# Running the grouped-query attention stage in the same program as the three stages before it, with its context read in split form

## The diff under test

l2 joins the program of l0, mlp and l1; the barrier and the clearing of semaphores between l1 and l2 go, and l1 no longer waits for its last store. All buffers of l2 get fixed places in SBUF (`L2_AT`). The first work of l2 is put inside the last bodies of l1: in the body of batch 5 the loads and splits of Wq, Wk and Wv; in that of batch 6 the load of x, mask, Wo and the split context, and Wo's split; in that of batch 7 the transposes of x and the q and k of steps 0 and 1; in the last body their way through DRAM. l2 no longer transposes the context: it reads the split one that l0 wrote, 1 MB into `cTk` for k and the same 1 MB again into `cTv` for v, in place of 0.5 MB of plain context. The PSUM bank of the transposed outputs of step 3 (`("BT", 3)`) moves from 0 to 2. Two of l1's bodies leave its loop and are written out.

```diff
+    if SPLIT:
+        T_BANK.update({("BT", 3): 2})
...
-    cT = al.sb("cT", [P, 2, KC, S], F32R)
+    if SPLIT:
+        cTk, cTv = al.sb("cTk", [P, 2, KC, S], F32R), al.sb("cTv", [P, 2, KC, S], F32R)
+    else:
+        cT = cTk = cTv = al.sb("cT", [P, 2, KC, S], F32R)
...
+    def sync_head(sp, n):
+        if n == NB - 3:
+            for j in range(3):
+                load_weight(sp, j)
+        elif n == NB - 2:
+            sp.wait_ge(prev.sem["out_st"], 16)
+            sp.dma_start(xin[:], rows_of(x_in, 0)).then_inc(sem["x_in"], 16)
+            load_mask(sp, 0)
+            sp.wait_ge(sem["w_lo"], KC)
+            load_weight(sp, 3)
+            sp.wait_ge(sem["w_lo"], 3 * KC)
+            split_context(sp, "c_in", cTk, 0)
+        elif n == NB:
+            for g in range(2):
+                stack_step(sp, 0, 0, None, False, g)
...
+    def stack_step(sp, v, vf, vb, B, g):
...                                            # the body of the loop over g, as before, and at its end:
+        if SPLIT and g == 0 and nxt(v):
+            sp.wait_ge(sem["pe_qk"], vf * STEPS + 1)
+            split_context(sp, "c_in", cTk, vf + 1)
...
+            if SPLIT and F:
+                if v == 0:
+                    sp.wait_ge(prev.sem["pe_O"], NB * TT)
+                else:
+                    sp.wait_ge(sem["pe_T"], ahead(v, u))
+                split_context(sp, "cv_in", cTv, vf)
+                if v == 0:
+                    for r, rsrc, w in late:
+                        sp.dma_start(rows[r][:], A[rsrc].partition_broadcast(P)).then_inc(sem["row_in"], 16)
...
+    def tensor_head(pe, place):
+        if place == "x":
+            pe.wait_ge(prev.sem["dve_G"], NB * 2)
+            turn(pe, -1, 0, "x", xsrc, 0)
+        elif place == ("qk", 0):
+            pe.wait_ge(sem["dve_T"], TT)
+            pe.wait_ge(sem["w_lo"], 2 * KC)
+            pe.wait_ge(sem["c_in"], 16)
+            qk_product(pe, 0, 0, 1)
+        else:
+            pe.wait_ge(sem["dve_e"], 1)
+            qk_product(pe, 1, 0, 1)
...                                            # body of l2 on TensorE
-                        pe.wait_ge(sem["dve_T"], ahead(v, u) - (2 if v else 0))
+                        pe.wait_ge(sem["dve_T"], ahead(v, u) - ((2 if back(v - 1) else 1) if SPLIT and v else 2 if v else 0))
...
-            if N:
-                turn(v, u, "c", csrc, vf + 1)
+            if N and not SPLIT:
+                turn(pe, v, u, "c", csrc, vf + 1)
...                                            # l1, on TensorE
+            final = ahead_of(vf) == NB - 1
+            if final:
+                ph.then.tensor_head(pe, "x")
             if F:
                 for t in range(TT):
+                    if final and t == 1:
+                        ph.then.tensor_head(pe, ("qk", 0))
...
+            if final:
+                ph.then.tensor_head(pe, ("qk", 1))
...                                            # l1, end of the stage on SyncE
-        sp.wait_ge(sem["out_st"], 16 * NB)
...
-        first.then, mlp.then = mlp, single
-        run(first, mlp, single)
-        run(attention_phase(nc, c, A, l2, places("l2", {})))
+        third = attention_phase(nc, c, A, l2, places("l2", L2_AT, SMALL), single)
+        first.then, mlp.then, single.then = mlp, single, third
+        run(first, mlp, single, third)
         run(attention_phase(nc, c, A, l3, places("l3", {})))
```

More of the change, by code:

```diff
@@ L258, in items @@
             return [(k, t) for k in lead if k in ("x", "c") for t in range(TT)]
-        has = {"y": outp(v), "O": outp(v), "BT": back(v), "V": front(v), "x": nxt(v), "c": nxt(v)}
+        has = {"y": outp(v), "O": outp(v), "BT": back(v), "V": front(v), "x": nxt(v), "c": nxt(v) and not SPLIT}
         out = [k for k in T_BANK if has[k[0]]]
@@ new lines, in stack_step @@
+    def stack_step(sp, v, vf, vb, B, g):
+        par = g % 2
+        sp.wait_ge(sem["act_e"], (vf * STEPS + g) + 1)
+        sp.wait_ge(sem["dve_e"], (vf * STEPS + g) + 1)
+        scr = c["scr"][g]
+        sp.dma_start(scr[:, 0:NE, :], E[:, par].bitcast(F32)).then_inc(e_written[par], 16)
+        if GQA and g == 0:
+            filled = vf * (16 * n_reads)
+            for gg in range(STEPS):
+                wait(sp, stacked[gg], filled)
+            sp.dma_start(c["scrk"], EK[:].bitcast(F32)).then_inc(sem["ek_w"], 16)
+            sp.wait_ge(sem["ek_w"], vf * 16 + 16)
+        written = (vf * 2 + g // 2) * 16 + 16
+        if B:
+            sp.wait_ge(sem["pe_a"], unit(vb, g, UNITS))
+        sp.wait_ge(e_written[par], written)
+        if not GQA and v == 0 and g == 0:
+            sp.wait_ge(c["mask_stored"], 32)
+        if GQA and v == 0 and g == 0:
+            sp.wait_ge(sem["ones_done"], SETS)
+        if GQA:
+            q = [scr[:, j, :].rearrange("(h d) t -> d h t", d=HD) for j in range(2)]
+            k = [c["scrk"][2 * HD * g:2 * HD * (g + 1), j, :].rearrange("(h d) t -> d h t", d=HD) for j in range(2)]
+            for r, (jq, jk) in enumerate(PAIRS):
+                pr = slice(r * HD, (r + 1) * HD)
+                sp.dma_start(qst[pr, g].bitcast(F32), q[jq]).then_inc(stacked[g], 16)
+                sp.dma_start(kst[pr, g].bitcast(F32), k[jk]).then_inc(stacked[g], 16)
+        else:
+            split = scr.rearrange("(h d) j t -> d h j t", d=HD)
+            sp.dma_start(st[0:HD, g, :, 0, :].bitcast(F32), split[:, :, 0, :]).then_inc(stacked[g], 16)
+            sp.dma_start(st[0:HD, g, :, 1, :].bitcast(F32), split[:, :, 3, :]).then_inc(stacked[g], 16)
+            sp.dma_start(st[HD:2 * HD, g].bitcast(F32), split[:, :, 0:2, :]).then_inc(stacked[g], 16)
+            sp.dma_start(st[2 * HD:3 * HD, g].bitcast(F32), split[:, :, 2:4, :]).then_inc(stacked[g], 16)
+            sp.dma_start(st[3 * HD:3 * HD + 1, g, :, 1, :].bitcast(F32),
+                         L["mask"][bass.ds(vf, 1)].rearrange("b (h t) -> b h t", h=HS)).then_inc(stacked[g], 16)
+        if SPLIT and g == 0 and nxt(v):
+            sp.wait_ge(sem["pe_qk"], vf * STEPS + 1)
+            split_context(sp, "c_in", cTk, vf + 1)
@@ L356, in body @@
                              cT[:].bitcast(F32)).then_inc(sem["c_st"], 16)
-            if GQA and F:
+            if GQA and F and not (SPLIT and v == 0):
                 wait(sp, sem["dve_mask"], vf)
-                sp.dma_start(mask_next[:], A["mask_Bx1xSxS2_ff0"][bass.ds(vf * S, S)].rearrange(
-                    "(t p) k -> p t k", p=P)).then_inc(sem["mask_in"], 16)
+                load_mask(sp, vf)
             for g in range(STEPS):
[L363 to L401, removed]
@@ L402, in body @@
+                if F and not (SPLIT and v == 0 and g < 2):
+                    stack_step(sp, v, vf, vb, B, g)
             if B:
@@ new lines, in high_weights @@
+    def high_weights(act, j):
+        _, _, w, n, scale = wunits[j]
+        if scale is None:
+            act.wait_ge(sem["gate_in"], 16)
+            nc.scalar.activation(gate[:, 1:2], gate[:, 0:1], ACT.Tanh).then_inc(sem["gate_done"], 1)
+            act.wait_ge(sem["gate_done"], 1)
+        if not W_T:
+            act.wait_ge(sem[f"w_in{j % 3}"], 16 * (j // 3 + 1))
+        for k in range(KC):
+            if W_T:
+                act.wait_ge(sem["wT_mm"], j * KC + (k + 1))
+            src = ps[:, 4 + k, :] if W_T else stage_of(j, n)[:, k]
+            if scale is None:
+                nc.scalar.activation(w[:, HI, k], src, ACT.Identity, scale=gate[:, 1:2]).then_inc(sem["w_hi"], 1)
+            else:
+                nc.scalar.activation(w[:, HI, k], src, ACT.Copy, scale=scale).then_inc(sem["w_hi"], 1)
@@ new lines, in high, with high_qk @@
+    def high(act, v, u, kind, dst):
+        for t in range(TT):
+            act.wait_ge(sem["pe_T"], item_no(v, u, (kind, t)) + 1)
+            nc.scalar.activation(dst[:, HI, :, t * P:(t + 1) * P],
+                                 ps[:, t_bank(v, (kind, t)), :].rearrange("p (k s) -> p k s", k=KC),
+                                 ACT.Copy).then_inc(sem["act_hi"], 1)
+    def high_qk(act, vf, g):
+        act.wait_ge(sem["pe_qk"], (vf * STEPS + g) + 1)
+        wait(act, e_written[g % 2], (vf * 2 + g // 2) * 16)
+        kcol = None if L["kcol"] is None else L["kcol"] + (0 if GQA else g)
+        kbias = None if kcol is None else c["cols"][:, kcol:kcol + 1]
+        qbias = None if L["qcol"] is None else c["cols"][:, L["qcol"] + g:L["qcol"] + g + 1]
+        if GQA:
+            if g == 0:
+                wait(act, sem["ek_w"], vf * 16)
+                nc.scalar.activation(EK[:, 0], ps[:, B_QK, S:2 * S], ACT.Identity, bias=kbias)
+            nc.scalar.activation(E[:, g % 2, 0], ps[:, B_QK, 0:S], ACT.Identity, bias=qbias).then_inc(sem["act_e"], 1)
+        elif qbias is None:
+            nc.scalar.activation(E[:, g % 2, 0:4:3, :], ps[:, B_QK, :].rearrange("p (j s) -> p j s", j=2),
+                                 ACT.Copy).then_inc(sem["act_e"], 1)
+        else:
+            nc.scalar.activation(E[:, g % 2, 0], ps[:, B_QK, 0:S], ACT.Identity, bias=qbias)
```

(133 more changed lines are left out.)

211 lines of the change are left out of this document (88 added, 123 removed), and 3 rows, old and new, of the table L2_AT.

## The computation

```python
def L1(h, ctx):                                  # single head, D = 512
    q, k, v = h @ Wq.T, ctx @ Wk.T, ctx @ Wv.T
    probs = softmax(q @ k.T / sqrt(512))         # 256 x 256 for each of 8 batches
    return h + alpha * ((probs @ v) @ Wo.T)

def L2(h, ctx, mask):                            # 32 query heads of 16, 8 key/value heads
    q, k, v = h @ Wq + bq, ctx @ Wk + bk, ctx @ Wv + bv
    attn = softmax(q_heads @ k_heads.T / 4 + mask)
    x = (attn @ v_heads).merge() @ Wo + bo + h
    return (x - mean(x)) * rsqrt(var(x) + 1e-6) * gamma + beta
```

## Baseline

| | |
|---|---|
| time, median of 3 | 1880.07 us |
| time of the profiled execution | 1877.83 us |
| its span | 1876.1 us |
| mean granted clock of TensorE | 0.968 |
| PE busy | 1716.2 us (91%) |
| DVE busy | 1053.8 us (56%) |
| ACT busy | 957.1 us (51%) |
| POOL busy | 290.0 us (15%) |
| DMA | 232.80 MB, mean 124 GB/s |

### Profiler output for the unedited kernel

How to read it: one execution, slowest core, us unless ns; L and a number is a source line. 1 busy time by engine, 2 the same in 40 slices (tenths; PEclk the granted TensorE clock), 3 DMA queues, 4 the chain that set the end, 5 groups by cost and what they waited for, 6 DMA issues and landing times. The chain is left out here.

```text
span 1876.1 us, 34718 instructions
## 1 busy us (share of the span) xinstructions
PE 1716.2 (91%) x11857; PEld 1407.3 (75%) x11857; DVE 1053.8 (56%) x2921; ACT 957.1 (51%) x2475; POOL 290.0 (15%) x256
## 2 busy tenths in 40 slices
PE   4999999989999999999948899999998589999997
PEld 3777777768888888899937777777775477788785
DVE  5666666744422222233337777888876466666654
ACT  3656656554222223223227777777775256655653
POOL 3111111330430310000010001111103321111100
PEclk9999999989999999999968999999999699999999
DMA  6656555644101021133353333444331455555542
GB/s 227 180 179 186 180 179 184 197 158 146 52 17 68 0 99 47 45 138 139 127 163 93 89 83 93 106 112 110 77 74 44 174 166 155 169 159 167 162 136 84
DMA packets 129312, 232.80 MB, mean 124 GB/s; under 512 B 12525, under 2 KB 47818, under 8 KB 127178
## 3 DMA queue, kind: packets, MB, share of 16 engines
q1 hardware_dynamic: 129226, 231.67, 40.5%
HBM read 158.16 MB, written 73.47 MB: 123 GB/s over the span
## 5 line engine op out<-in xcount | busy, mean ns | idle before, releaser
L541 ACT ACTIVATE l_Pb<-ps,l_negmax 128x256 f32<-128x256 f32 x512 | 236.1, 474 | 205.5 <-DVE l_negmax L673 205.5
L650 DVE COPY l_PTb<-ps 128x512 f32<-128x512 f32 x256 | 176.4, 689 | 267.5 <-PE ps L889 267.2
L889 PEld LDWEIGHTS ps<-ident,l_Pb 128*128 128x128 f32 x2048 | 223.1, 142 | 105.6 <-issue 92.2
L889 PE MATMUL ps<-ident,l_Pb 128*128 128x128 f32 x2048 | 283.2, 282 | 1.4 <-ACT l_PTb L526 1.3
L538 ACT ACTIVATE l_Pb<-l_Pb,l_negmax 128x256 f32<-128x256 f32 x512 | 218.5, 498 | 94.8 <-DVE l_negmax L668 94.3
L839 PE MATMUL ps<-l_xT,l_wq 128*128 128x256 f32 x1152 | 217.4, 310 | 19.9 <-DVE l_E L729 6.1
L839 PEld LDWEIGHTS ps<-l_xT,l_wq 128*128 128x128 f32 x1152 | 168.0, 200 | 33.1 <-DVE l_E L729 12.7
L668 DVE CUSTOM_DVE_ANT_0 l_Pb<-ps,l_maskN 128x256 f32<-128x256 f32 x512 | 187.1, 420 | 1.0 <-issue 0.9
L1276 PE MATMUL ps<-mlp_w,mlp_gT 128*128 128x512 f32 x768 | 186.9, 391 | 0.0
L1259 PE MATMUL ps<-mlp_xT,mlp_w 128*128 128x512 f32 x768 | 184.6, 392 | 0.0
L526 ACT ACTIVATE l_PTb<-ps 128x512 f32<-128x512 f32 x256 | 151.8, 593 | 60.2 <-PE ps L889 58.2
(11 more groups left out here) (172 smaller groups left out, 2386.6 us busy)
## 6 DMA issues: line engine op xcount, KB each, us to landing
split<-l_E SPq DMA_DIRECT2D x64, 512.0 KB, 2.7
l_st<-split SPq DMA_DIRECT2D x128, 256.0 KB
l_st<-split SPq DMA_DIRECT2D x128, 128.0 KB
l_cin<-in_ctx SPq DMA_DIRECT2D x24, 512.0 KB, 6.6
hidden<-l_xo SPq DMA_DIRECT2D x24, 512.0 KB, 3.1
l_xin<-hidden SPq DMA_DIRECT2D x24, 512.0 KB, 4.2
l_xres<-hidden SPq DMA_DIRECT2D x24, 512.0 KB, 4.8
l_qst<-split SPq DMA_DIRECT2D x96, 128.0 KB
```

The source lines that it names most:

```text
L541: last = nc.scalar.activation(Pb[:, t, h], ps[:, B_A + t, (h % 2) * S:(h % 2 + 1) * S], ACT.Exp, bias=negmax[:, t, h:h + 1], accum_out=sum ...
L650: nc.vector.tensor_copy(PTb[:, sp_[1] % 2, 1, 2 * p:2 * p + 2, :], ps[:, B_PT + 1, :].rearrange("p (h s) -> p h s", h=2)).then_inc(sem["dv ...
L889: last = nc.tensor.transpose(ps[:, B_PT + kt, hh * S + t * P:hh * S + (t + 1) * P], Pb[:, t, 2 * p + hh, kt * P:(kt + 1) * P], ident[:])
```

## On the chip

New time over old: 0.985, so faster.

| | before | after |
|---|---|---|
| time, median (lowest to highest) | 1878.95 us (1876.4 to 1881.77), 4 runs | 1850.8 us (1849.21 to 1852.24), 4 runs |
| span of the profiled execution | 1876.1 us | 1850.5 us |
| mean granted clock of TensorE | 0.968 | 0.972 |
| PE busy | 1716.2 us | 1708.3 us |
| DMA | 232.80 MB | 245.42 MB |

The changed kernel takes 0.985 of the time before (95% interval 0.9831 to 0.9868), 28.2 us less. 1850.8 us is in the forecast range, 5.8 us above the forecast of 1845. The executions of one kernel differ by some microseconds, and the two profiled ones are 25.6 us apart.

The account below looks back on a forecast made before the run. The prediction held that only waits bind TensorE at the seam and that TensorE bounds l2. Savings of 27 us at the seam and 8 us inside l2 sum to 35 us, giving 1845 us, between 1832 and 1860.

Parts of the forecast that it names:

- The seam: Between l1 and l2: sooner first scores and a full clock, less a wait and slower last bodies, save 27 us.
- first scores that start sooner: Between l1 and l2: first scores of l2 start near 955 us, 30 us sooner.
- the next two steps run at 1.00 clock, for about 4 us: Behind l2's first scores: two steps run at 1.00 clock in place of 0.50, gaining about 4 us.
- The wait for v's context: In l2's first batch: the first V product may wait about 3 us for cTv, issued late behind cTk.
- the 4 us charged for l1's slower last bodies: In l1's last bodies: weight splits and 4 MB of extra loads hold up ScalarE, VectorE and xres loads, 4 us.
- Inside l2: In l2's seven batches: each loses the context transposes, about 1.1 us net, 8 us in all.
- The way to the other side: In l2: larger context loads delay q and k reads 5 us in eight batches, giving 1885 us; slower has chance 0.03.
- The move of the one PSUM bank: In l2's batches: the wait for the moved bank gives back some of the gain; no size of its own.

## Looking back

### Why the prediction was right in its sum, and where it was wrong

**What made the kernel faster.** Before, l2's chain of loads, weight splits, transposes, q and k, and their way through DRAM started when l1 had ended, and TensorE did little for 37 us. After, the chain runs beside l1's last bodies: from the start of l1's last output product to the first scores of l2 it is 3.9 us in place of 40.2. That this overlap is the cause, and not the missing barrier alone, was shown by leaving out one part and then both. With everything in one program and no barrier, but none of l2's first work inside l1, the kernel took 1881.2 us, the time of before. With the loads and weight splits alone inside l1 it took 1862.2 us; with x's transposes, q, k and the way through DRAM there too, 1850.8 us. So 19 us belong to the loads and splits (in the version without them x had to wait for all four weights, with 8.6 us of idle time ahead of q, so their share is rather too large, and a few microseconds that the missing barrier is worth may hide in it) and 11.4 us to the rest. Taken by each one's ratio to the runs of the kernel before that stood beside it, the parts are about 17 and 13 us.

**The seam, forecast as 27 us: right in sum by luck, with two errors that cancelled.** The forecast was 30 us for first scores that start sooner, 4 more for a full clock behind them, less 3 for a wait and less 4 for slower last bodies of l1. The first scores were forecast near 955 us, and came at 953.22. l1's last output product was forecast to end near 954 and ended at 952.3. The trace after runs 1.7 us ahead already before the changed part, so the lead of 28.3 us at the first batch boundary is 26.6 us of the seam's own.
- The step that failed is "the next two steps run at 1.00 clock, for about 4 us". The stretch from the first scores to x's transposes grew, from 19.6 to 23.2 us. The clock was 1.00 when it began, had fallen to 0.50 by 960 us, and stayed there to 970: the scores are made in small units that wait for VectorE one by one, and PE was busy for 3.4 of the 5 us in which the clock fell. With transposes of no use filled into these waits the clock stayed at 1.00 and the stretch was 20.5 us. Less its 1.95 us of wait for v's context this is 18.5 us (an estimate), 1.1 below the 19.6 of before, so even a full clock would have given little of the 4 us.
- The wait for v's context was forecast as 3 us and was 1.72, but it cost more than its length. In the version that cuts the later context loads to 8 KB it is gone, the clock comes up again about 6 us earlier, and the same stretch is 19.2 us, 4.0 less. So the clock and the late context lengthen the stretch together, and what the two take can't be added.
- Of the 4 us charged for l1's slower last bodies about 2 are seen: TensorE stalls 1.63 us for VectorE, which is busy with the weight splits, in the body of batch 6, which is 20.2 us long in place of 18.2. The late xres loads (VectorE idle 8.14 us for one of them) cost TensorE nothing. The first scores came 30.2 us sooner (985.12 to 953.22, less the 1.7 us), as was forecast without that charge, and the 2 us are already in their time. So the charge was one too many, and it made up for the stretch that grew: 30.2 us less 3.6 us is the measured 26.6.

The line of VectorE that shows that wait in the kernel after:

```profile
920.54 1.41 DVE L1662 SCALAR_TENSOR_TENSOR l_xo<-ps,l_fac,l_xres 128x512 f32<-128x512 f32 x2 [8.14 <-DMA l_xres<-hidden]
```

**Inside l2, forecast as "1.1 us times seven, 8 us": wrong, it was 2.3 us the other way.** This is the mis-sized term, and more than explains why the time is 5.8 us above the forecast. The prediction priced the context transposes at their own length at full clock, 1.1 us (the 1.78 us that it starts from was measured with the clock lowered), at a place where TensorE waits for VectorE in any case. Without them the output transposes wait 1.17 us instead of 0.57, and from x's transposes to the first scores of the next batch it is 7.81 us in place of 8.40 where the clock stays up: 0.6 us each, not 1.1. And the transposes had kept TensorE busy. With them gone the clock fell behind five boundaries (it had behind two of the same seven), at 1.6 to 1.8 us each for four of them (7.81 against 9.40 to 9.62; 8.60 at the first). With eight useless transposes put back in their place the batches from the second boundary on took 56.1 us, instead of up to 57.8, and the kernel 1845.6 us, close to the forecast 1845, though not by the forecast's way.

**The way to the other side, context loads that delay each batch by 5 us: not there.** With those loads cut to 8 KB the periods did not move by more than 0.03 us from the second boundary on. The loads count only at the seam. There the second batch's 1 MB for k is issued ahead of a store of q that SyncE awaits: its next issue came 6.8 us behind the store's, and 4.2 us with the small loads. So the first batch's 1 MB for v was issued 4.1 us later (958.65 in place of 954.58), and TensorE awaited it for 1.72 us; with the small loads that wait is gone. The Trainium skill, page "DMA: Bandwidth & Descriptors", section "Queues, rings and completion order", has it that a DMA engine consumes descriptors in ring order. The 6.8 against 4.2 us for the store behind the large load agree with that.

**The move of the one PSUM bank** was forecast to give back some of the gain. Put back alone it made the kernel 9 us slower (1860.0 us): q and k then wait 0.95 us for VectorE, which divides the outputs, and the clock falls behind all seven boundaries in place of five. In the traces 4.2 us are lost in the six periods and 3.5 us behind the last boundary. So the move was worth its longer wait.

Left open: why the clock falls behind some boundaries and not behind others with the same waits. The pattern isn't chance: five kernels with that boundary had the same periods (56.1, 57.6, 57.7, 57.8, 57.8 to within 0.1 us). The stretch behind l2's last boundary is 130 to 131 us in three kernels and 134 to 137 in the others, the kernel before among them. Much of that is the clock again. Some 57 us behind that boundary TensorE waits 2.15 us ahead of a V product. In the three kernels the clock stays at 1.00 there, and from this product to the next output transposes behind a wait it is 13.9 us; in the others it falls to 0.50 at the product or just behind it, and the same way is 16.8 to 17.1 us. Why it falls in some and not in others is open, with one trace of each.

### What to carry to other kernels

When a stage's first work is a long chain (load, split, product, a way through DRAM, product), move the whole chain into the bodies of the stage before; merging the programs without it brought nothing that could be measured here. Price a removed instruction by the wait that ends last at its place, and not by its length: 1.08 us of transposes were worth 0.6, and less than nothing where the clock fell. Where TensorE is left with several short waits close together, look at its granted clock behind them, and try cheap filler work before taking more work away.

### What the runs showed of the hardware

TensorE's clock falls to its lower level (0.50 of 2.4 GHz, 1.2 GHz) without any long idle time: at the boundaries three waits of 0.64, 0.32 and 1.17 us within 5 us stood ahead of it, and behind the first scores waits of 0.2 to 0.5 us. The same three waits did not always do it: at the last boundary they were 0.65, 0.33 and 1.17 us and the clock stayed at 1.00. Useless 128x128 transposes count as work for it: eight of them (1.06 us) at each boundary held the clock at 1.00 from the second boundary on, and 46 at the seam held it there behind the first scores. The Trainium skill, page "TensorE: Matmul & The Clock Gate", says in the section "What's actually happening" that throttled is the default state and activity releases it, and in "A second HAM failure mode: psum-queue depth-cycling" that frequent short idles between groups of matmuls can make the clock swing between its two levels. On the first, the traces show the release: with TensorE busy for all of the 5 us from 970 to 975 the clock rose from 0.50, to a mean of 0.82 in these 5 us. Which level is the default they don't show. On the second they agree, with 9.58 against 7.81 us for the same work behind a boundary.
